# Every second tile's neighbour sum of two graph-attention layers moved from VectorE to TensorE

## The chip, the cores and the metric

The kernel runs on one core of one Trainium2 chip. The metric is the device time of one execution in microseconds (us), as the median of several runs. The core has five engines with instruction streams of their own, which meet only at semaphores: TensorE (matmuls into PSUM), VectorE, ScalarE, GpSimd and SyncE; the last three also issue DMAs.

## The reference, cut to what matters

Four graph-attention layers over 4096 nodes of 256 features. Each normalises its input, projects it, and replaces each node by a softmax-weighted sum over its neighbours, plus a residual. The graph is a 4096x4096 0/1 matrix with few ones in a row. Layers 0 and 1:

```python
h = jnp.maximum(_layernorm(x), 0.0)            # layer 0
Wh = (h @ W).reshape(n, 4, 64)
e = leaky_relu(s_i[:, None, :] + s_j[None, :, :], 0.2)
alpha = softmax(where(adj == 0, -inf, e), axis=1)
x = x + elu(einsum('ijh,jhd->ihd', alpha, Wh))
...
h = jnp.maximum(_layernorm(x), 0.0)            # layer 1, one head
hW = h @ W
e = leaky_relu(s1[:, None] + s2[None, :], 0.01)
x = x + hW + softmax(where(adj > 0, e, NEG_INF), axis=1) @ h
```

Layer 2 is like layer 0 without the elu and with a bias; layer 3 is attention with queries, keys and values on the same graph.

## The kernel before, in words

A first stage, some 260 us long, reads the adjacency matrix, turns it into a list of neighbours for each node, sorts the nodes by degree, and projects layer 0. From then on the kernel is sparse. The 4096 nodes are 32 tiles of 128. A tile has `KS` neighbour slots, 3 to 23 for the sorted tiles, and the tuple `ORDER` says in which order they are worked on; tile n below is the n-th in that order. With the node itself a tile has r = `KS[ORDER[n]] + 1` rows of 256 floats in each of the 128 partitions. In the order of work the even tiles 0, 2, ... 30 have 6, 7, 8, 8, 7, 13, 10, 24, 15, 11, 14, 12, 13, 12, 11 and 10 rows, the odd ones 4 to 11.

A layer L goes through its 32 tiles, all engines at once, each in the order in which its own stream is written:

- GpSimd (`gp_gather`, L754) gathers the neighbours' rows from the layer's table in DRAM into a ring in SBUF (`s_ring`), one indirect DMA for each slot: 276 in a layer. Before the gathers of tile n it waits until tiles 0 to n-4 have been summed and their place in the ring is free (`L.after`, semaphore `agg`). SyncE loads the nodes' own rows (`sp_own`).
- VectorE (`vec_layer`) scores a tile (`vec_ahead`: `vec_scores` L1252 to L1256, in layer 0 also L1297), normalises the softmax (`vec_normal`, L1283 and L1291), multiplies the rows by their weights in place (`vec_weigh`, L1339), sums them (`vec_sum`, L1355, output `s_y`), adds the result to the residual x (`vec_finish`, L1384 and L1386) and takes mean and variance of the new x (`vec_stats`, L1020 to L1025). `vec_apart` (L1398) adds layer 1's projection to x. It is written one tile ahead: tile n+1 is scored behind the sum of tile n and normalised behind tile n's statistics.
- ScalarE (`act_layer`) takes the exponentials of the scores (`act_exp`, L918, four heads in layer 0, one in layer 1), layer 0's elu (`act_below`, L926 and L928), the scale of the layer norm (`act_scale`), the normalised rows (`act_hidden`, L874), the copy of their transpose out of PSUM (`act_turned`, L883) and the next layer's table rows (`act_row`), which it also stores.
- TensorE (`pe_layer`) transposes the normalised rows (`pe_hidden`, L1512) and projects them for the next layer (`pe_project`, L1540).

A layer's gathers start when the table that the layer before makes is stored in full: the last tile's sum, residual, statistics, projection and store stand between two layers' gathers. The weights of layers 2 and 3 are prepared on VectorE once, behind tile 16 of layers 0 and 1 (`vec_weights`).

Of the kernel before, what the change touches and what calls it, by code (L numbers as in the profile page):

```python
# [15 lines left out]
D = 256  # L16
T = N // P
# [6 lines left out]
KS = (23, 14, 13, 12, 12, 11, 11, 10, 10, 10, 9, 9, 9, 9, 8, 8, 8, 8, 8, 7, 7, 7, 7, 6, 6, 6, 6, 5, 5, 5, 4, 3)  # L24
ORDER = (29, 31, 23, 25, 20, 21, 19, 28, 24, 26, 3, 27, 12, 30, 0, 22, 1, 18, 7, 9, 2, 15, 6, 16, 4, 17, 5, 14, 8, 10, 11, 13)
# [3 lines left out]
SPARED = 3  # L29
# [21 lines left out]
LAYERS = [Layer(0, 4, 0.2, 1e30), Layer(1, 1, 0.01, 9e15), Layer(2, 4, 0.2, 1e9), Layer(3, 4, None, None)]  # L51
# [399 lines left out]
class Sparse:  # L451
# [6 lines left out]
    def __init__(self, nc, ctx, io, ps):  # L458
        self.io, self.ps = io, ps
        sem = lambda n: ctx.enter_context(nc.semaphore("s_" + n))  # L460
# [203 lines left out]
    def sp_own(self, e, L, n):  # L664

        if L.after[n + 1]:
            e.wait_ge(self.agg, T * L.n + L.after[n + 1])
        src = self.pair(self.pay_d if L.n == 0 else self.tab_d[L.n][0:N, :], n)
        a = D if L.n == 0 else 0
        own = [L.at[m] + KS[ORDER[m]] * L.slot for m in (n, n + 1)]  # L670
        self.sp_dma(e, self.both(own[0], own[1], L.mine), src[:, :, a:a + L.mine], self.own_sem(n))
        if L.n == 3:
            self.sp_dma(e, self.both(own[0] + L.slot, own[1] + L.slot, D), self.pair(self.q_d, n), self.own_sem(n))
# [72 lines left out]
    def gp_gather(self, e, L, n):  # L746
        t = ORDER[n]
        g = self.rows(L, n)
        if L.n == 0:
            e.wait_ge(self.listed, 4 - t // 8)  # L750
        if L.after[n]:
            e.wait_ge(self.agg, T * L.n + L.after[n])
        for k in range(KS[t]):
            e.indirect_dma_start(g[:, k, 0:L.row], None, self.tab_d[L.n],  # L754
                                 bass.IndirectOffsetOnAxis(ap=self.idx[:, t, k:k + 1], axis=0)).then_inc(self.gat[n % 8], 16)
# [165 lines left out]

    def act_below(self, e, n):

        y, em = self.y[:, n % 2, :], self.em[:, n % 2, :]
        e.wait_ge(self.agg, n + 1)
        e.activation(em, y, ACT.Relu, scale=-1.0).then_inc(self.ex_in)  # L926
        e.wait_ge(self.ex_in, n + 1)
        e.activation(em, em, ACT.Exp, scale=-1.0).then_inc(self.ex_out)  # L928
# [20 lines left out]
    def act_layer(self, e, L):  # L949
        l = L.n + 1  # L950
        if L.n in (0, 3):
            e.preload_act_table_set("natural_log_exp_and_others")
        if l == 4:
            self.act_query(e, 0)
            self.act_query(e, 1)
        self.act_exp(e, L, 0)
        for n in range(T):
            if l == 4:
                self.act_spare(e, n)
                if n + 1 < T:  # L960
                    self.act_exp(e, L, n + 1)
                if n + 2 < T:
                    self.act_query(e, n + 2)
                continue
            if l == 1:
                self.act_below(e, n)
            if n + 2 < T:
                self.act_exp(e, L, n + 1)
            self.act_scale(e, l, n)
            self.act_hidden(e, l, n)  # L970
            if n + 2 == T:
                self.act_exp(e, L, n + 1)
# [375 lines left out]
    def vec_sum(self, e, L, n):  # L1348

        g, y, k = self.rows(L, n), self.y[:, n % 2, :], KS[ORDER[n]] + 1  # L1350
        e.wait_ge(self.weighed, T * L.n + n + 1)
        if L.n == 3:
            self.vec_sum3(e, n)
        else:
            e.tensor_reduce(y, g[:, :, 0:D].rearrange("p k d -> p d k"), AX, ALU.add).then_inc(self.agg)  # L1355
        e.wait_ge(self.agg, T * L.n + n + 1)

    def vec_sum3(self, e, n):

# [17 lines left out]
    def vec_finish(self, e, L, n):  # L1377

        vs, t = self.vs, ORDER[n]
        x, y = self.xs[:, t, :], self.y[:, n % 2, :]  # L1380
        if L.n == 0:
            e.wait_ge(self.xs_in[t // 4], 16)
            e.wait_ge(self.ex_out, n + 1)
            e.scalar_tensor_tensor(x, y, 0.0, x, ALU.max, ALU.add).then_inc(self.v)  # L1384
            e.wait_ge(self.v, vs.up())
            e.scalar_tensor_tensor(x, self.em[:, n % 2, :], -1.0, x, ALU.add, ALU.add).then_inc(self.x_new)  # L1386
        elif L.n == 1:
            e.wait_ge(self.normal, T * L.n + n + 1)
# [22 lines left out]
    def vec_layer(self, e, L):  # L1411
        l = L.n + 1
        if L.n == 0:
            self.vec_lists(e)
        if L.n == 1:
            e.wait_ge(self.hw_ok, T)
        if L.n == 2:
            self.vec_symmetric(e)
        self.vec_ahead(e, L, 0)
        self.vec_normal(e, L, 0)  # L1420
        for n in range(T):
            last = n + 2 >= T
# [92 lines left out]
    def pe_project(self, e, l, n):  # L1515
# [26 lines left out]
            x = e.matmul(o[:, 0:cols], self.ones[0:1, :], bx[0:1, 0:cols], start=False, stop=True)  # L1542
        x.then_inc(self.projected)

    def pe_layer(self, e, L):
        if L.n == 2:
            e.wait_ge(self.missed_ok, 1)
            e.matmul(self.bank(6, 0, 1)[0:1, :], self.missed[:, 0:1], self.ones[:, 0:1], start=True,
                     stop=True).then_inc(self.met_sum)
            e.wait_ge(self.sym_ok, 1)  # L1550
        if L.n < 3:
            for n in range(T):
                self.pe_hidden(e, L.n + 1, n)
                self.pe_project(e, L.n + 1, n)

# [125 lines left out]
```

## Time and profile before

| | |
|---|---|
| median of 3 runs | 1817.11 us (1815.76 to 1820.87) |
| the profiled execution | 1815.47 us, its span 1813.7 us |
| busy share of the span | VectorE 82%, GpSimd 62%, ScalarE 29%, TensorE 28% |
| gathers, L754 | 1104, 950 ns each |
| VectorE sums, L1355 | 96 in layers 0 to 2, 430.4 us, 4483 ns each |
| VectorE weighing, L1339 | 96, 260.5 us, 2714 ns each |
| granted TensorE clock | 0.555 of 2.4 GHz over the span |

The span is the time from the first instruction to the last on the core. The shares are averages over stages with different limits: a stage is read by what its engines wait for. A granted clock of 0.50 is the level of 1.2 GHz, 1.00 that of 2.4 GHz. Ends of matmuls are modelled, so two matmuls that overlap in the rows show their pace by their starts.

### The profile page before, as it was taken

The page shows a single profiled execution, that of the slowest core. Times are in us where ns is not written, and L with a number is a line of the kernel's source. Part 1 is how long each engine was busy: PE and PEld are TensorE (multiplying, and loading weights), DVE is VectorE, ACT ScalarE, POOL GpSimd, SP SyncE. Part 2 cuts the span into 40 slices and gives each one's busy share as a digit, 9 for nine tenths or more (in the row PEclk, how much of TensorE's full clock was granted, in tenths as well). Part 3 has the DMA queues.
Part 4 walks back from the last instruction along what each step waited for, and adds up shares of the span by engine and source line. Part 5 has one row for each costly group of instructions (what it writes and reads, how often), then busy time and mean ns, then how long its engine had stood idle before and what let it go on. Part 6 is the DMA issues. An engine that isn't in the chain of part 4 may idle for free.

```text
span 1813.7 us, 11165 instructions
## 1 busy us (share of the span) xinstructions
PE 516.6 (28%) x2091; PEld 265.4 (15%) x2092; DVE 1495.7 (82%) x2358; ACT 521.5 (29%) x2035; POOL 1116.6 (62%) x1201
## 2 busy tenths in 40 slices
PE   4763102321122235313333375255552000000000
PEld 3551101110111112101111122122220000000000
DVE  3769938978999969769988698598884996999996
ACT  3330003432333223212222243133232442233332
POOL 1000167777777367777776577777763777577772
PEclk8775555555555555555555577566665555555555
DMA  9999669555444245554444365555545777577771
GB/s 351 387 393 387 208 239 207 142 121 129 130 131 131 65 141 139 142 117 131 135 133 113 99 178 156 132 161 148 156 141 168 241 234 225 166 233 216 234 231 57
DMA packets 169075, 328.52 MB, mean 181 GB/s; under 512 B 37790, under 2 KB 80807, under 8 KB 169000
## 3 DMA queue, kind: packets, MB, share of 16 engines
q0 software_dynamic: 65920, 197.88, 40.0%
q1 hardware_dynamic: 81320, 104.47, 17.1%
q10 hardware_dynamic: 21760, 25.40, 4.1%
q14 instruction: 56, 0.46, 0.1%
q8 instruction: 19, 0.31, 0.1%
HBM read 288.94 MB, written 38.72 MB: 181 GB/s over the span
## 4 chain that ended last, share of the span: by engine, by line
POOL 34%; DVE 33%; issue 24%; DMA 4%; SPq 2%; ACT 1%; PE 1%; POOLq 0%; ACTq 0%; DVEq 0%
POOL s_ring L754 32%; DVE s_y L1355 8%; DVE s_ring L1339 5%; DVE s_sc L1269 4%; DVE s_ring L1267 4%; DVE s_y L1367 3%; DMA s_ring<-s_tab,s_idx 2%; SPq L609 2%; POOL s_pay L743 2%; DVE ps L1364 1%; DVE s_stat L1020 1%; DMA s_adj<-in_adj_dram 1%; DVE s_xs L1386 1%; DVE s_xs L1391 1%; DVE s_xs L1384 1%
## 5 line engine op out<-in xcount | busy, mean ns | idle before, releaser
L754 POOL DMA_INDIRECT s_ring<-s_tab,s_idx x1104 | 1048.7, 950 | 434.7 <-issue 363.3
L1355 DVE TENSOR_REDUCE s_y<-s_ring 128x256 f32<-128x1792 f32 (+9 forms) x96 | 430.4, 4483 | 3.3
L1339 DVE TENSOR_TENSOR s_ring<-s_ring,ps 128x1792 f32<-128x1792 f32 (+9 forms) x96 | 260.5, 2714 | 2.3
L918 ACT ACTIVATE s_pr<-s_sc,s_least 128x9 f32<-128x9 f32 (+12 forms) x384 | 114.0, 299 | 436.6 <-DVE s_least L1256 260.0
L743 POOL DMA_INDIRECT s_pay<-s_pay_t,s_rank_i x32 | 31.6, 987 | 221.3 <-DVE s_rank_i L1130 211.8
L1512 PE MATMUL ps<-s_ident,s_hb 128*128 128x128 f32 x128 | 41.5, 424 | 366.3 <-ACT s_hb L874 344.0
L1540 PE MATMUL ps<-s_wx,s_hT 128*128 128x258 f32 (+1 forms) x256 | 134.8, 682 | 31.6 <-ACT s_hT L883 30.6
L1532 PE MATMUL ps<-s_wx,s_hT 128*128 128x512 f32 x128 | 113.7, 1041 | 34.4 <-ACT s_hT L883 33.9
L1252 DVE SCALAR_TENSOR_TENSOR s_sc<-s_ring 128x28 f32<-128x28 f32 (+18 forms) x96 | 18.2, 189 | 122.4 <-DMA s_ring<-s_tab,s_idx 120.1
L1267 DVE TENSOR_TENSOR s_ring<-s_ring,ps 128x2304 f32<-128x2304 f32 (+12 forms) x32 | 86.9, 2716 | 38.8 <-DMA s_ring<-s_tab,s_idx 36.3
L938 ACT ACTIVATE s_ring<-s_ring,s_pr 128x64 f32<-128x64 f32 x384 | 95.1, 333 | 75.0 <-DVE s_pr L1287 75.0
L1512 PE MATMUL ps<-s_ident,s_tb 128*128 128x128 f32 x64 | 22.1, 448 | 296.2 <-ACT s_tb L893 240.2
L1269 DVE TENSOR_REDUCE s_sc<-s_ring 128x36 f32<-128x2304 f32 (+12 forms) x32 | 87.0, 2720 | 1.1
L1540 PEld LDWEIGHTS ps<-s_wx,s_hT 128*128 128x128 f32 x256 | 75.1, 323 | 69.7 <-ACT s_hT L883 55.4
L1512 PEld LDWEIGHTS ps<-s_ident,s_hb 128*128 128x128 f32 x128 | 17.6, 193 | 395.8 <-ACT s_hb L874 373.1
L918 ACT ACTIVATION_READ_ACCUMULATOR s_pr<-s_sc,s_least 128x1 f32 x384 | 71.6, 187 | 0.0
L918 ACT ACTIVATE ps<-s_sc,s_least 128x9 f32<-128x9 f32 (+12 forms) x32 | 8.7, 271 | 214.2 <-DVE s_least L1256 214.2
L1367 DVE TENSOR_REDUCE s_y<-ps 128x256 f32<-128x2560 f32 (+8 forms) x32 | 65.1, 2033 | 1.1
L1346 DVE TENSOR_TENSOR ps<-s_ring,ps 128x2304 f32<-128x2304 f32 (+9 forms) x38 | 62.7, 1650 | 1.3
L926 ACT ACTIVATE s_em<-s_y 128x256 f32<-128x256 f32 x32 | 13.3, 416 | 175.3 <-DVE s_y L1355 175.3
L1512 PEld LDWEIGHTS ps<-s_ident,s_tb 128*128 128x128 f32 x64 | 9.3, 204 | 318.9 <-ACT s_tb L874 318.9
L883 ACT ACTIVATE s_hT<-ps 128x256 f32<-128x256 f32 x96 | 36.9, 384 | 55.9 <-PE ps L1512 39.6
(173 smaller groups left out, 1226.3 us busy)
## 6 DMA issues: line engine op xcount, KB each, us to landing
s_adj<-in_adj_dram SPq DMA_DIRECT2D x32, 2048.0 KB, 20.2
s_ring<-s_tab,s_idx POOLq DMA_INDIRECT x1104, 3.0
s_tab<-s_tb ACTq DMA_DIRECT2D x16, 512.0 KB, 3.3
s_ring<-s_tab SPq DMA_DIRECT2D x16, 512.0 KB, 4.7
s_ring<-s_pay SPq DMA_DIRECT2D x16, 264.0 KB, 3.1
s_tab<-s_tb ACTq DMA_DIRECT2D x16, 264.0 KB, 2.7
s_ring<-s_tab SPq DMA_DIRECT2D x16, 264.0 KB, 3.2
s_tab<-s_pay_t ACTq DMA_DIRECT2D x16, 260.0 KB, 7.0
```

What stands on the lines that cost most here:

```text
L743: e.indirect_dma_start(self.pay_d, bass.IndirectOffsetOnAxis(ap=self.rank_i[:, t:t + 1], axis=0), self.pay[:, t, :], None).then_inc(self.s ...
L754: e.indirect_dma_start(g[:, k, 0:L.row], None, self.tab_d[L.n], bass.IndirectOffsetOnAxis(ap=self.idx[:, t, k:k + 1], axis=0)).then_inc(se ...
L918: m = e.activation(p[:, :, h], s[:, :, h], ACT.Exp, bias=self.least[:, j, h:h + 1], scale=-1.0, accum_out=self.total[:, j, h:h + 1])
L938: m = e.activation(v, v, ACT.Copy, scale=p[:, k, h:h + 1])
L1267: e.tensor_tensor(keys, keys, wide(self.bank(self.told_bank(n), 0, D), 1, k + 1), ALU.mult).then_inc(self.v)
L1269: e.tensor_reduce(s, keys.rearrange("p k (h d) -> p k h d", h=4), AX, ALU.add).then_inc(self.v)
L1339: e.tensor_tensor(g, g, wide(p, 3, L.hd), ALU.mult).then_inc(self.weighed)
L1355: e.tensor_reduce(y, g[:, :, 0:D].rearrange("p k d -> p d k"), AX, ALU.add).then_inc(self.agg)
L1367: e.tensor_reduce(y, over(self.product(0, b - SPARED + 1)), AX, ALU.add).then_inc(self.agg if b == k else self.v)
L1512: x = e.transpose(self.bank(self.turn_bank(n), P * k, P), h[:, P * k:P * k + P], self.ident[:])
L1532: e.matmul(o, self.hT[:, j, k, :], wx[:, k, D:3 * D], start=(k == 0), stop=False)
L1540: x = e.matmul(o[:, 0:cols], self.hT[:, j, k, :], wx[:, k, 0:cols], start=(k == 0), stop=(k == 1 and l == 1))
```

## The change

In layers 0 and 1 the even tiles are no longer summed by VectorE's L1355. TensorE multiplies each of the tile's weighed rows by the unit matrix and accumulates them in PSUM bank 1 (`pe_sum`), and VectorE and ScalarE read the sum from there (`sum_of`). The odd tiles are summed as before. The streams are written anew around it. On VectorE an even tile is weighed, then the next tile is scored, normalised and weighed, and only then the even tile's residual and statistics are done; the odd tile's sum stands behind them. On TensorE the sum of tile n+1 stands ahead of the transposes of the odd tile n. On ScalarE an even tile's iteration begins with the exponentials of the tile after it. Waits for a sum are split in two semaphores, `added` for TensorE's sums and `agg` for VectorE's. Preparing the next weights moves from tile 16 to tile 17. Layers 2 and 3 are not changed.

```diff
+    def by_tensor(self, L, n):
+        return L.n < 2 and n % 2 == 0
...
+    def sum_of(self, L, n):
+        if self.by_tensor(L, n):
+            return self.bank(4 + n % 2 if L.n == 3 else 1, 0, D)
+        return self.y[:, n % 2, :]
...
     def gp_gather(self, e, L, n):
...
         if L.after[n]:
-            e.wait_ge(self.agg, T * L.n + L.after[n])
+            self.wait_sums(e, L, L.after[n])
...
     def act_layer(self, e, L):
...
+            if l < 3 and n % 2 == 0:
+                self.act_exp(e, L, n + 1)
             if l == 1:
                 self.act_below(e, n)
-            if n + 2 < T:
+            if n + 2 < T and (l == 3 or n % 2):
                 self.act_exp(e, L, n + 1)
             self.act_scale(e, l, n)
             self.act_hidden(e, l, n)
-            if n + 2 == T:
+            if n + 2 == T and l == 3:
                 self.act_exp(e, L, n + 1)
...
     def vec_layer(self, e, L):
...
             self.vec_weigh(e, L, n)
...
+            if L.n < 2 and n % 2 == 0:
+                self.vec_ahead(e, L, n + 1)
+                self.vec_normal(e, L, n + 1)
+                continue
+            if L.n < 2:
+                self.vec_sum(e, L, n - 1)
+                self.vec_finish(e, L, n - 1)
+                self.vec_stats(e, l, n - 1)
             self.vec_sum(e, L, n)
...
+    def pe_sum(self, e, L, n):
+        k, g, spared = KS[ORDER[n]] + 1, self.rows(L, n), SPARED if L.n == 3 else 0
+        a = D if L.n == 3 else 0
+        e.wait_ge(self.weighed, T * L.n + n + 1)
+        if n > 1:
+            e.wait_ge(self.x_new, T * L.n + n - 1)
+        for m in range(spared, k):
+            x = e.matmul(self.sum_of(L, n), self.ident[:], g[:, m, a:a + D], start=(m == spared), stop=(m == k - 1 and not spared))
...
+        x.then_inc(self.added)
...
     def pe_layer(self, e, L):
...
             for n in range(T):
+                if L.n < 2 and n == 0:
+                    self.pe_sum(e, L, 0)
+                if L.n < 2 and n % 2 and n + 1 < T:
+                    self.pe_sum(e, L, n + 1)
                 self.pe_hidden(e, L.n + 1, n)
                 self.pe_project(e, L.n + 1, n)
```

`sp_own` has the same split wait as `gp_gather`. For an even tile `vec_sum` only waits for `added`.

What this makes of the streams is shown at layer 0's tile 10, of 13 rows, and tile 11, of 6. VectorE before: the weighing of tile 10 (L1339, 13x256), its sum, the scores of tile 11, then tile 10's residual and statistics and tile 11's normalisation.

```order
L1339 TENSOR_TENSOR s_ring<-s_ring,ps 128x13x256
L1355 TENSOR_REDUCE s_y<-s_ring 128x256
L1252 SCALAR_TENSOR_TENSOR s_sc<-s_ring 128x24
L1254 SCALAR_TENSOR_TENSOR s_sc<-s_sc 128x24
L1256 TENSOR_REDUCE s_least<-s_sc 128x4
L1297 CAST s_idx<-s_ring 128x5
L1398 TENSOR_TENSOR s_xs<-s_xs,ps 128x256
L1384 SCALAR_TENSOR_TENSOR s_xs<-s_y,s_xs 128x256
L1386 SCALAR_TENSOR_TENSOR s_xs<-s_em,s_xs 128x256
```

VectorE now, from the same weighing on (L1374; the changed file's lines are numbered anew): tile 11 is scored, normalised (L1318, L1326) and weighed at once, then comes tile 10's residual (L1419, from PSUM) and statistics, then the sum of tile 11 (L1390).

```order
L1374 TENSOR_TENSOR s_ring<-s_ring,ps 128x13x256
L1287 SCALAR_TENSOR_TENSOR s_sc<-s_ring 128x24
L1289 SCALAR_TENSOR_TENSOR s_sc<-s_sc 128x24
L1291 TENSOR_REDUCE s_least<-s_sc 128x4
L1332 CAST s_idx<-s_ring 128x5
L1318 RECIPROCAL s_total<-s_total 128x4
L1326 TENSOR_TENSOR ps<-s_pr,s_total 128x24
L1374 TENSOR_TENSOR s_ring<-s_ring,ps 128x6x256
L1419 SCALAR_TENSOR_TENSOR s_xs<-ps,s_xs 128x256
L1421 SCALAR_TENSOR_TENSOR s_xs<-s_em,s_xs 128x256
```

The reciprocal L1318, which reads ScalarE's exponentials of tile 11, now follows the scores of tile 11 directly. TensorE now, at the same place: the projection of tile 8, the sum of tile 10 (L1598, 13 matmuls), the transposes and projection of tile 9, then the transposes of tile 10. Before, the transposes and projections stood there (as L1512 and L1540) without L1598.

```order
L1585 MATMUL ps<-s_wx,s_hT 128x258 x2
L1598 MATMUL ps<-s_ring,s_ident 128x256 x13
L1557 MATMUL ps<-s_ident,s_tb 128x128 x2
L1585 MATMUL ps<-s_wx,s_hT 128x258 x2
L1557 MATMUL ps<-s_ident,s_tb 128x128 x2
```

The transposes of tile 9 moved behind the sum of tile 10. ScalarE now, at the same place: the normalised rows of tile 9 (L907), the table row of tile 8, the copy of tile 9's transpose (L916), the exponentials of tile 11 (L951, four heads), and layer 0's elu of tile 10 (L959, from PSUM).

```order
L907 ACTIVATE s_tb<-s_xs,s_stat 128x256
L926 ACTIVATE s_tb<-ps 128x2
L916 ACTIVATE s_hT<-ps 128x256
L951 ACTIVATE s_pr,s_total<-s_sc,s_least 128x6 x4
L959 ACTIVATE s_em<-ps 128x256
```

The exponentials of tile 11 still stand behind the copy of tile 9's transpose, but no longer behind the elu of tile 10.

## Rows read from the trace of the kernel before

**Rows 1.** GpSimd in time order, gathers: start, duration, operation, idle before it

```profile
264.35 0.98 POOL L754 DMA_INDIRECT s_ring<-s_tab,s_idx  x1 [5.69 <-DVE s_idx L1237]
...
374.86 0.94 POOL L754 DMA_INDIRECT s_ring<-s_tab,s_idx  x1 [0.30 <-issue]
...
402.44 0.95 POOL L754 DMA_INDIRECT s_ring<-s_tab,s_idx  x1 [0.30 <-issue]
...
609.63 0.95 POOL L754 DMA_INDIRECT s_ring<-s_tab,s_idx  x1 [0.30 <-issue]
642.43 0.94 POOL L754 DMA_INDIRECT s_ring<-s_tab,s_idx  x1 [31.85 <-issue]
...
987.51 0.95 POOL L754 DMA_INDIRECT s_ring<-s_tab,s_idx  x1 [0.30 <-issue]
```

**Rows 2.** Busy time by stage, layers 0 and 1: PE, PEld, DVE, ACT, POOL; PEclk

```profile
280.00:622.00 342.00, 83.27 (x180) 43.92 (x180) 314.70 (x436) 117.28 (x485) 250.46 (x264) 0.50 0.54 131
643.00:987.00 344.00, 119.08 (x240) 58.81 (x240) 287.18 (x373) 73.53 (x241) 260.52 (x275) 0.50 0.52 136
```

**Rows 3.** VectorE in time order, layer 0, tile 10's sum and tile 14's scores

```profile
366.51 6.10 DVE L1355 TENSOR_REDUCE s_y<-s_ring 128x256 f32<-128x3328 f32 x1
...
411.77 0.26 DVE L1252 SCALAR_TENSOR_TENSOR s_sc<-s_ring 128x96 f32<-128x96 f32 x1 [13.59 <-DMA s_ring<-s_tab,s_idx]
```

**Rows 4.** VectorE in time order, layer 0, tile 29 of ten rows

```profile
600.07 2.82 DVE L1339 TENSOR_TENSOR s_ring<-s_ring,ps 128x2560 f32<-128x2560 f32 x1
602.92 4.72 DVE L1355 TENSOR_REDUCE s_y<-s_ring 128x256 f32<-128x2560 f32 x1
607.68 0.20 DVE L1252 SCALAR_TENSOR_TENSOR s_sc<-s_ring 128x40 f32<-128x40 f32 x1
...
608.36 0.41 DVE L1398 TENSOR_TENSOR s_xs<-s_xs,ps 128x256 f32<-128x256 f32 x1
608.69 0.42 DVE L1384 SCALAR_TENSOR_TENSOR s_xs<-s_y,s_xs 128x256 f32<-128x256 f32 x1
...
610.35 0.17 DVE L1283 RECIPROCAL s_total<-s_total 128x4 f32<-128x4 f32 x1
...
610.80 2.82 DVE L1339 TENSOR_TENSOR s_ring<-s_ring,ps 128x2560 f32<-128x2560 f32 x1
```

**Rows 5.** TensorE in time order, layer 0: a projection's matmuls, a tile's transposes

```profile
438.19 0.80 PE L1540 MATMUL ps<-s_wx,s_hT 128*128 128x258 f32 x1 [0.47 <-ACT s_hT L883]
...
439.20 0.64 PE L1540 MATMUL ps<-s_wx,s_hT 128*128 128x258 f32 x1
439.64 0.64 PE L1540 MATMUL ps<-s_wx,s_hT 128*128 128x258 f32 x1
...
611.82 0.69 PE L1512 MATMUL ps<-s_ident,s_tb 128*128 128x128 f32 x2 [7.48 <-ACT s_tb L893]
```

**Rows 6.** ScalarE in time order, layer 0: first and last of eight exponential instructions, transpose copy

```profile
608.45 0.30 ACT L918 ACTIVATE s_pr<-s_sc,s_least 128x10 f32<-128x10 f32 x1
...
609.53 0.18 ACT L918 ACTIVATION_READ_ACCUMULATOR s_pr<-s_sc,s_least 128x1 f32 x1
...
612.55 0.38 ACT L883 ACTIVATE s_hT<-ps 128x256 f32<-128x256 f32 x1 [0.72 <-PE ps L1512]
```

**Rows 7.** Busy time in stretches of layer 2's TensorE bursts, columns as Rows 2

```profile
1068.52:1075.35 6.83, 6.36 (x10) 2.73 (x11) 6.59 (x9) 2.13 (x10) 5.04 (x6) 0.50 0.42 114
1075.35:1078.76 3.41, 1.04 (x5) 0.29 (x3) 3.18 (x5) 2.27 (x9) 2.76 (x3) 1.00 0.42 110
1079.18:1082.17 2.99, 2.99 (x4) 1.18 (x4) 2.85 (x6) 0.75 (x5) 2.38 (x3) 0.50 1.00 312
```

**Rows 8.** VectorE in time order, end of layer 0: tile 31

```profile
621.05 0.20 DVE L1252 SCALAR_TENSOR_TENSOR s_sc<-s_ring 128x40 f32<-128x40 f32 x1
...
626.98 4.72 DVE L1355 TENSOR_REDUCE s_y<-s_ring 128x256 f32<-128x2560 f32 x1
```

**Rows 9.** VectorE in time order, end of layer 1: tile 31

```profile
990.91 0.17 DVE L1252 SCALAR_TENSOR_TENSOR s_sc<-s_ring 128x10 f32<-128x10 f32 x1 [0.46 <-DMA s_ring<-s_tab,s_idx]
```

More of the change, by code:

```diff
@@ L482, in __init__ @@
         self.weighed, self.shared, self.spared, self.agg = sem("weighed"), sem("shared"), sem("spared"), sem("agg")
+        self.added = sem("added")
         self.ex_in, self.ex_out, self.x_new, self.out = sem("ex_in"), sem("ex_out"), sem("x_new"), sem("out")
@@ L591, in weight_bank, with sums, wait_sums, wait_sum @@
         return self.bank(0, 128 * (n % 2), k * H).rearrange("p (k h) -> p k h", h=H)
+    def by_tensor(self, L, n):
+        return L.n < 2 and n % 2 == 0
+    def sums(self, L, c):
+        mine = [sum(self.by_tensor(M, m) for m in range(T)) for M in LAYERS[0:L.n]]
+        p = sum(mine) + sum(self.by_tensor(L, m) for m in range(c))
+        return p, T * L.n + c - p
+    def wait_sums(self, e, L, c):
+        p, v = self.sums(L, c)
+        if p:
+            e.wait_ge(self.added, p)
+        if v:
+            e.wait_ge(self.agg, v)
+    def wait_sum(self, e, L, n):
+        p, v = self.sums(L, n + 1)
+        if self.by_tensor(L, n):
+            e.wait_ge(self.added, p)
+        else:
+            e.wait_ge(self.agg, v)
+    def sum_of(self, L, n):
+        if self.by_tensor(L, n):
+            return self.bank(4 + n % 2 if L.n == 3 else 1, 0, D)
+        return self.y[:, n % 2, :]
     def product(self, a, n):
@@ L666, in sp_own @@
         if L.after[n + 1]:
-            e.wait_ge(self.agg, T * L.n + L.after[n + 1])
+            self.wait_sums(e, L, L.after[n + 1])
         src = self.pair(self.pay_d if L.n == 0 else self.tab_d[L.n][0:N, :], n)
@@ L922, in act_below @@
     def act_below(self, e, n):
-        y, em = self.y[:, n % 2, :], self.em[:, n % 2, :]
-        e.wait_ge(self.agg, n + 1)
+        y, em = self.sum_of(LAYERS[0], n), self.em[:, n % 2, :]
+        self.wait_sum(e, LAYERS[0], n)
         e.activation(em, y, ACT.Relu, scale=-1.0).then_inc(self.ex_in)
@@ L1353, in vec_sum @@
             self.vec_sum3(e, n)
-        else:
+        elif not self.by_tensor(L, n):
             e.tensor_reduce(y, g[:, :, 0:D].rearrange("p k d -> p d k"), AX, ALU.add).then_inc(self.agg)
-        e.wait_ge(self.agg, T * L.n + n + 1)
+        self.wait_sum(e, L, n)
     def vec_sum3(self, e, n):
@@ L1379, in vec_finish @@
         vs, t = self.vs, ORDER[n]
-        x, y = self.xs[:, t, :], self.y[:, n % 2, :]
+        x, y = self.xs[:, t, :], self.sum_of(L, n)
         if L.n == 0:
@@ L1425, in vec_layer @@
                 self.vec_ahead(e, L, n + 1)
+            if L.n < 2 and n % 2 == 0:
[6 more added lines that the diff above has]
+                self.vec_stats(e, l, n - 1)
             self.vec_sum(e, L, n)
-            if L.n < 3 and not last:
+            if L.n < 3 and (not last or L.n < 2 and n + 1 < T):
                 self.vec_ahead(e, L, n + 1)
+            if L.n == 0 and n > 3:
+                self.vec_apart(e, n - 4)
             if L.n == 0 and n > 2:
@@ L1437, in vec_layer @@
                 self.vec_normal(e, L, n + 1)
-            if L.n < 2 and n == T // 2:
+            if L.n < 2 and n == T // 2 + 1:
                 self.vec_weights(e, LAYERS[L.n + 2])
@@ L1543, in pe_project @@
         x.then_inc(self.projected)
+    def pe_sum(self, e, L, n):
[6 more added lines that the diff above has]
+            x = e.matmul(self.sum_of(L, n), self.ident[:], g[:, m, a:a + D], start=(m == spared), stop=(m == k - 1 and not spared))
+        if spared:
+            e.wait_ge(self.spared, n + 1)
+        for m in range(spared):
+            x = e.matmul(self.sum_of(L, n), self.ident[:], g[:, m, a:a + D], start=False, stop=(m == spared - 1))
+        x.then_inc(self.added)
     def pe_layer(self, e, L):
```

## Prediction

> **What bounds the kernel now.** I read the order of time on GpSimd first. The gathers of layer 0 run from 264.35 to 610.58 and those of layer 1 from 642.43 to 988.46 [rows 1]: 276 each, one per 1.25 us, and between two of them there is never more than the 0.30 us that every gather has ahead of it. So GpSimd waits for nobody inside a layer. A layer lasts 276 x 1.25 = 345 us, and to this comes the way from the last gather to the next layer's first, 31.9 us behind layer 0. VectorE's saved time can shorten only that way; but if VectorE falls back, GpSimd waits for room in the ring, or the way grows.
>
> The busy time by stage says how near VectorE is to that: 314.7 of 342 us in layer 0, 287.2 of 344 in layer 1, with TensorE at 83 and 119 us and at the 1.2 GHz level throughout [rows 2]. In layer 0 VectorE is behind: it scores tile 31 at 621.05 [rows 8], 10.5 us after that tile's last gather was issued. It was level only at tile 14, where it waited 13.59 us for 23 gathers [rows 3]. In layer 1 it waits for the gathers to the end [rows 9]. So the two layers must be reckoned apart, and layer 0 decides.
>
> **What is removed.** Sixteen sums a layer: 4.72 us for ten rows [rows 4], 0.47 us a row. The even tiles have 181 rows, 11.3 in the mean, so 5.3 us a pair of tiles leave VectorE.
>
> **What is added.** TensorE does not work beside VectorE's next step here, and the order of the streams shows why. VectorE can normalise the odd tile only with ScalarE's exponentials. These stand behind the copy of the transpose of the odd tile before; that transpose now stands behind the sum on TensorE; and the sum waits for the weighing of the even tile. So from the end of an even tile's weighing VectorE waits for:
>
> - the sum. Matmuls of 258 columns start 0.43 us apart at the 1.2 GHz level, with 0.58 before the second [rows 5]: 0.16 + 0.43r for r rows, weight loads included, since each of these has its own;
> - two transposes, 0.69 [rows 5]; their copy, 0.38; four exponentials, 608.45 to 609.71, 1.26 [rows 6]; four hand-overs like the 0.04 from the transposes' end (612.51) to the copy [rows 5, 6], 0.2.
>
> Together 2.7 + 0.43r. Beside it lies only the scoring of the odd tile, 607.68 to 608.36, 0.7 us [rows 4]. Against the 0.47r removed, a pair changes by 2.7 - 0.7 - 0.04r = **2.0 - 0.04r**: VectorE is not relieved but some 1.5 us a pair later. The rest moves without price: residual, statistics and the two L1398 of a pair are the same instructions in another place, the elu (now behind the exponentials) lies beside the odd tile's weighing, and preparing the weights is only one tile later. For TensorE reading the ring and for VectorE reading the sum in PSUM I take nothing: L1398 reads PSUM in 0.41, L1384 SBUF in 0.42 [rows 4]. The first pair has no transpose to wait for, and VectorE waits for gathers there anyway.
>
> **Layer 0, up to tile 14.** Pairs 2/3 to 8/9 have even tiles of 7, 8, 8 and 7 rows: 4 x 2.0 - 0.04 x 30 = 6.8 us. So late is the sum of tile 10, for which the gathers of tile 14 wait. Its slack: the sum ended at 372.61 [rows 3], the gather started at 374.86 [rows 1], less the regular 0.30: 1.95. GpSimd waits 6.8 - 1.95 = **4.9 us**. VectorE's wait at tile 14 takes up its own delay, but not this one.
>
> **Layer 0, from tile 14.** Eight pairs with 112 rows: 16 - 0.04 x 112 = 11.5 us, at the 1.2 GHz level. VectorE no longer waits for gathers there, so its delays add up. But the clock can rise inside such a burst. In layer 2 the rows show a burst of matmuls whose first 6.83 us were granted 0.50 and the next stretch 1.00, and another with 2.99 us at 0.50 before it rose [rows 7]. I let the first 5 us of each sum with its transposes (0.85 + 0.43r) run at the low level, between these two, and halve the rest, as 2.4 GHz is twice 1.2. That gives back 3.1 us for the 24 rows of tile 14, 1.15 for 15 rows, 0.95 for 14, 0.7 for 13, 0.5 for each 12 and 0.3 for each 11: 7.5 in all. Left: **4.0 us**.
>
> **Last pair.** From the weighing of tile 30 to the sum of tile 31 it was 610.80 to 626.98 [rows 4, 8], 16.2 us, since tile 31 was scored behind tile 30's statistics. Now: weighing 2.82, wait 7.0, normalising 0.45, weighing 2.82, residual and statistics of tile 30 1.66 (608.69 to 610.35) [rows 4]: 14.8. **-1.4 us**.
>
> **Layer 1.** One head instead of four saves 0.9 us of the wait, its scoring has two instructions more, and VectorE waits for gathers anyway: within a pair nothing. At its end VectorE waits for tile 31's gathers [rows 9], and then tile 30's residual and statistics, which were done before, stand in the way: 1.66 less one instruction of 0.46, **+1.2 us**.
>
> **Sum.** 4.9 + 4.0 - 1.4 + 1.2 = +8.7 us on the profiled 1815.5, so 1824.2; on the median of 1817.1, **1825.8 us**.
>
> **Rivals.** *The chip gives the sums the full clock early.* The Trainium skill, "TensorE: Matmul & The Clock Gate", Part 1, says that the throttled clock is the default and that activity lifts it; the rise inside the bursts [rows 7] agrees, and denser sums would then cost half. With 3 us at the low level in place of 5, each of eight pairs gets 1 us more and the short ones before tile 14 some 0.5: VectorE is hardly later, 1815 to 1820, no change. What speaks against it is that layers 0 and 1 never left 0.50 [rows 2], and that TensorE idles before each sum.
>
> *Faster.* If a row cost under about 0.3 us from the first matmul on, VectorE would be at the gathers' heels at tile 31. Their last is issued at 610.58; in layer 1 the scores start 2.4 us behind that (988.46 to 990.91) [rows 1, 9], so here at 613.0. With 7.0 us to the sum of tile 31 (0.7, 1.3, 0.45, 2.82, 1.66) that stands at 620, where it was at 626.98: -7.0, and with layer 1's +1.2, 1811.3. This is the most that can be gained, as long as a gather takes 1.25 us.
>
> *Weight loads do not overlap.* If each matmul waits 0.33 us for its own load of the unit matrix, 175 rows cost 58 us in layer 0, and layer 1's idle time hides most there: about 1880. The 0.43 us per matmul with changing weights [rows 5] speaks against it.
>
> *Gathers get quicker without the sums.* The Trainium skill, "SBUF — State Buffer", on its two separate sides, says that an operation of VectorE that holds the port pair it shares with GpSimd keeps GpSimd from writing descriptors. Fewer sums would then free the gathers. But a gather takes 0.95 us while VectorE is idle (402.44) and 0.94 while it works (374.86) [rows 1, 3]; 0.01 x 552 would be 5 us less, 1820.
>
> **How the numbers follow.** Forecast 0.64, early clock 0.18, faster 0.07, weight loads 0.05, quicker gathers 0.02, others 0.04. The likeliest case itself reaches from 1819 (clock after 4 us) to 1833 (clock never rises: +16). To leave out no more than 2 in 10 I add the early clock: 1813 to 1834. A measurement of this kernel tells about 0.3%, 5.5 us, from no change: slower (over 1822.6) is the forecast but for its low end, and the weight loads, 0.63; same 0.31; faster 0.06, as even its case stands at that edge.
>
> **What the profile of the changed kernel would show.** Right: in layer 0 the reciprocal of each odd tile idles about 2 + 0.43r us for ScalarE's exponentials; TensorE's sums run 0.43 us a row at 0.50, long ones partly at 1.00; GpSimd waits 4 to 5 us before tile 14's gathers; the weighing of tile 30 starts near 619.7 (610.80 + 8.9); layer 1's first gather starts near 650; layer 1 still lasts 345 us from first to last gather. Wrong, if VectorE is level with the gathers at layer 0's end, if the reciprocals do not wait, or if GpSimd waits in layer 1.

## The result and the profile after

The changed kernel takes 1858.84 us in the median of 8 runs (1854.98 to 1861.85), the kernel before 1816.26 in 8 runs beside it: ratio 1.0232, 95% interval 1.0219 to 1.0244, slower by 42.6 us. The forecast was 1825.8, with a range to 1834: the sign was right, the size was not. The profiled execution took 1861.47 us, its span is 1859.7 us, 46.0 longer than before.

GpSimd in time order shows where the time lies (start, duration, operation, idle before it), as [rows 1] did: the first gather of layer 0, a wait before tile 14, the last gather of layer 0, the first and the last of layer 1, and the first of layer 2.

```profile
265.98 0.98 POOL L787 DMA_INDIRECT s_ring<-s_tab,s_idx  x1 [5.84 <-DVE s_idx L1272]
...
388.96 0.95 POOL L787 DMA_INDIRECT s_ring<-s_tab,s_idx  x1 [5.93 <-issue]
...
630.43 0.95 POOL L787 DMA_INDIRECT s_ring<-s_tab,s_idx  x1 [0.30 <-issue]
678.68 0.94 POOL L787 DMA_INDIRECT s_ring<-s_tab,s_idx  x1 [47.31 <-issue]
...
1023.97 0.94 POOL L787 DMA_INDIRECT s_ring<-s_tab,s_idx  x1 [0.30 <-issue]
1054.22 0.94 POOL L787 DMA_INDIRECT s_ring<-s_tab,s_idx  x1 [29.30 <-DMA s_tab<-s_tb]
```

From layer 0's first gather to layer 1's it is 412.7 us, where it was 378.1: **+34.6**. Of this, 15.5 are the way behind the last gather (47.31 against 31.85), and the other 19.1 are waits of GpSimd inside the layer, 5.93 the longest. From layer 1's first gather to layer 2's it is 375.5 against 367.7, **+7.8**, of which 7.6 lie behind the last gather: from first to last it is still 346 us. Layer 2's first gather in the kernel before:

```profile
1010.16 0.94 POOL L754 DMA_INDIRECT s_ring<-s_tab,s_idx  x1 [21.70 <-DMA s_tab<-s_tb]
```

The 1.6 us by which layer 0's first gather comes later (265.98 against 264.35) are no part of the loss, since that gather starts between 263.5 and 266.4 over all the versions below, which share the stage in front.

The busy time by stage (PE, PEld, DVE, ACT, POOL; PEclk) answers to [rows 2]; the last two stretches are the sum of tile 26 of layer 0, split where its clock rises:

```profile
280.00:651.00 371.00, 170.02 (x517) 121.94 (x518) 228.42 (x415) 112.87 (x478) 251.52 (x265) 0.66 0.50 122
689.00:1026.00 337.00, 198.00 (x574) 133.80 (x574) 205.55 (x351) 71.25 (x238) 254.57 (x268) 0.67 0.51 133
600.30:605.79 5.49, 5.49 (x13) 4.42 (x14) 0.55 (x4) 0.00 (x0) 4.05 (x5) 0.50 0.38 109
605.79:608.07 2.28, 2.28 (x13) 2.00 (x12) 0.00 (x0) 0.00 (x0) 0.94 (x1) 1.00 0.40 112
```

VectorE has 86 us less to do in layer 0 (228.42 against 314.70) and the layer is longer. What it waits for stands in the same pair of tiles, 26 (12 rows) and 27 (9 rows). VectorE in time order (in it and below, brackets give the idle time and what ended it), beside [rows 4]:

```profile
596.90 3.35 DVE L1374 TENSOR_TENSOR s_ring<-s_ring,ps 128x3072 f32<-128x3072 f32 x1
...
600.76 0.16 DVE L1332 CAST s_idx<-s_ring 128x8 int32<-128x8 f32 x1
610.28 0.18 DVE L1318 RECIPROCAL s_total<-s_total 128x4 f32<-128x4 f32 x1 [9.36 <-ACT s_pr L951]
```

TensorE in time order, beside [rows 5]:

```profile
600.30 8.14 PE L1598 MATMUL ps<-s_ring,s_ident 128*128 128x256 f32 x24 [6.54 <-DVE s_ring L1374]
608.28 0.38 PE L1557 MATMUL ps<-s_ident,s_tb 128*128 128x128 f32 x2
```

ScalarE in time order, beside [rows 6]:

```profile
608.70 0.38 ACT L916 ACTIVATE s_hT<-ps 128x256 f32<-128x256 f32 x1 [10.78 <-PE ps L1557]
608.98 0.30 ACT L951 ACTIVATE s_pr<-s_sc,s_least 128x9 f32<-128x9 f32 x1
...
610.05 0.19 ACT L951 ACTIVATION_READ_ACCUMULATOR s_pr<-s_sc,s_least 128x1 f32 x1
```

The links are those of the prediction, in its order: weighing, sum, transposes, copy, exponentials, reciprocal. But the sum of **12 rows is 24 records** of TensorE, not 12. Thirteen of them start in 5.49 us at the 1.2 GHz level, 0.42 apart, and the others follow 0.21 apart once the granted clock is 1.00. A row so costs 0.85 us at the low level and 0.43 at the high one. The Trainium skill, "FP8 and Floating Point Precision", section "TensorE Precision Notes", says that a true fp32 product takes four passes through the array. The trace agrees: 0.85 us at 1.2 GHz are some 1020 cycles, four for each of the 256 columns.

VectorE's groups in layer 0 (busy time, mean ns of one | idle time before, and what ended it):

```profile
L1419 DVE SCALAR_TENSOR_TENSOR s_xs<-ps,s_xs 128x256 f32<-128x256 f32 x16 | 6.7, 418 | 2.3 <-ACT s_em L961 2.3
L1287 DVE SCALAR_TENSOR_TENSOR s_sc<-s_ring 128x36 f32<-128x36 f32 (+13 forms) x33 | 6.6, 200 | 31.7 <-DMA s_ring<-s_tab,s_idx 31.2
L1318 DVE RECIPROCAL s_total<-s_total 128x4 f32<-128x4 f32 x32 | 5.5, 173 | 128.1 <-ACT s_pr L951 128.1
```

The same two groups of the kernel before:

```profile
L1252 DVE SCALAR_TENSOR_TENSOR s_sc<-s_ring 128x36 f32<-128x36 f32 (+13 forms) x33 | 6.5, 198 | 35.3 <-DMA s_ring<-s_tab,s_idx 34.4
L1283 DVE RECIPROCAL s_total<-s_total 128x4 f32<-128x4 f32 x32 | 5.4, 168 | 3.1 <-ACT s_pr L918 3.1
```

These account for layer 0. The reciprocals wait 125.0 us more, the 181 rows taken off at 0.47 give back 85, the waits for gathers are 3.6 shorter: +36, and layer 1's first gather is 36.3 later (678.68 against 642.43), the 1.6 us ahead of layer 0 included.

The end of layer 0, tile 31, in VectorE's order, beside [rows 8]: its scores are 29.3 us later, its sum 36.3.

```profile
650.38 0.19 DVE L1287 SCALAR_TENSOR_TENSOR s_sc<-s_ring 128x40 f32<-128x40 f32 x1
...
658.44 0.18 DVE L1318 RECIPROCAL s_total<-s_total 128x4 f32<-128x4 f32 x1 [7.29 <-ACT s_pr L951]
...
663.29 4.73 DVE L1390 TENSOR_REDUCE s_y<-s_ring 128x256 f32<-128x2560 f32 x1
```

The end of layer 1, tile 31, beside [rows 9]:

```profile
1027.37 0.17 DVE L1287 SCALAR_TENSOR_TENSOR s_sc<-s_ring 128x10 f32<-128x10 f32 x1 [0.87 <-DMA s_ring<-s_tab,s_idx]
...
1034.99 0.16 DVE L1316 RECIPROCAL s_share<-s_total 128x1 f32<-128x1 f32 x1 [6.40 <-ACT ps L951]
```

VectorE still scores this tile as soon as its gathers are in, and then waits 6.40 us for the exponentials, because the sum of tile 30 stands ahead of them.

### The profile page after: what moved, and what is told of

Same layout as the page of the kernel before. It is cut to its first block, busy times and chain, and to the rows that moved or that the text cites. A ratio compares the mean times of both kernels' runs of the same rounds, so it can differ in the third digit from the quotient of the medians.

```text
span 1859.7 us, 12781 instructions
## 1 busy us (share of the span) xinstructions
PE 693.7 (37%) x2815; PEld 431.3 (23%) x2816; DVE 1327.7 (71%) x2326; ACT 517.8 (28%) x2035; POOL 1116.8 (60%) x1201
## 4 chain that ended last, share of the span: by engine, by line
DVE 32%; POOL 25%; issue 23%; PE 10%; DMA 4%; ACT 3%; SPq 2%; POOLq 0%; DVEq 0%; ACTq 0%
POOL s_ring L787 23%; PE ps L1598 9%; DVE s_ring L1374 6%; DVE s_y L1390 5%; DVE s_sc L1304 4%; DVE s_ring L1302 4%; DVE s_y L1402 3%; DMA s_ring<-s_tab,s_idx 2%; SPq L642 2%; POOL s_pay L776 2%; DVE ps L1399 1%; DVE s_stat L1055 1%; ACT s_pr L951 1%; DMA s_adj<-in_adj_dram 1%; DVE s_xs L1421 1%
## 5 line engine op out<-in xcount | busy, mean ns | idle before, releaser
L1598 PE MATMUL ps<-s_ring,s_ident 128*128 128x256 f32 x724 | 233.5, 496 | 229.1 <-DVE s_ring L1374 229.1
L1390 DVE TENSOR_REDUCE s_y<-s_ring 128x256 f32<-128x2304 f32 (+12 forms) x64 | 264.3, 4130 | 1.1
L1374 DVE TENSOR_TENSOR s_ring<-s_ring,ps 128x1792 f32<-128x1792 f32 (+9 forms) x96 | 260.5, 2714 | 2.3
L1598 PEld LDWEIGHTS ps<-s_ring,s_ident 128*128 128x128 f32 x724 | 183.9, 259 | 288.8 <-DVE s_ring L1374 252.0
L951 ACT ACTIVATE s_pr<-s_sc,s_least 128x9 f32<-128x9 f32 (+12 forms) x384 | 114.1, 300 | 433.8 <-DVE s_least L1291 256.3
L916 ACT ACTIVATE s_hT<-ps 128x256 f32<-128x256 f32 x96 | 36.9, 384 | 336.6 <-PE ps L1557 320.7
L1577 PE MATMUL ps<-s_wx,s_hT 128*128 128x512 f32 x128 | 108.9, 1000 | 34.5 <-ACT s_hT L916 34.0
L1585 PE MATMUL ps<-s_wx,s_hT 128*128 128x258 f32 (+1 forms) x256 | 106.0, 554 | 31.4 <-ACT s_hT L916 30.3
L1318 DVE RECIPROCAL s_total<-s_total 128x4 f32<-128x4 f32 x96 | 16.9, 176 | 139.5 <-ACT s_pr L951 136.0
L1557 PE MATMUL ps<-s_ident,s_hb 128*128 128x128 f32 x128 | 35.9, 374 | 206.6 <-ACT s_hb L907 184.3
L1316 DVE RECIPROCAL s_share<-s_total 128x1 f32<-128x1 f32 x32 | 5.1, 159 | 107.8 <-ACT ps L951 107.8
L1585 PEld LDWEIGHTS ps<-s_wx,s_hT 128*128 128x128 f32 x256 | 60.2, 260 | 59.8 <-ACT s_hT L916 49.6
L889 ACT ACTIVATE s_stat<-s_stat 128x1 f32<-128x1 f32 x96 | 27.8, 289 | 166.1 <-DVE s_stat L1058 166.1
L951 ACT ACTIVATION_READ_ACCUMULATOR s_pr<-s_sc,s_least 128x1 f32 x384 | 71.8, 187 | 0.0
```

The costliest lines, as they stand in the source:

```text
L951: m = e.activation(p[:, :, h], s[:, :, h], ACT.Exp, bias=self.least[:, j, h:h + 1], scale=-1.0, accum_out=self.total[:, j, h:h + 1])
L1374: e.tensor_tensor(g, g, wide(p, 3, L.hd), ALU.mult).then_inc(self.weighed)
L1577: e.matmul(o, self.hT[:, j, k, :], wx[:, k, D:3 * D], start=(k == 0), stop=False)
L1585: x = e.matmul(o[:, 0:cols], self.hT[:, j, k, :], wx[:, k, 0:cols], start=(k == 0), stop=(k == 1 and l == 1))
L1598: x = e.matmul(self.sum_of(L, n), self.ident[:], g[:, m, a:a + D], start=(m == spared), stop=(m == k - 1 and not spared))
```

## Experiments

The theory (A) was that the chain from the sum to the exponentials lies on VectorE's path, and that its sum is twice as dear as forecast. Eight kernels asked whether it is the sum's price, the link, or the mere order, what the price hangs on, in which layer it is paid, and what can be had.

**Half the rows.** TensorE leaves out every second row of a sum.

```diff
-        for m in range(spared, k):
-            x = e.matmul(..., start=(m == spared), stop=(m == k - 1 and not spared))
+        for m in range(0, k, 2):
+            x = e.matmul(..., start=(m == 0), stop=(m + 2 >= k))
```

> The changed kernel, but TensorE sums only every second row of an even tile (the other rows are left out of the sum), so that a sum costs half; order and waits are as in the change. Theory A (the mis-sized term is the price of a row: each row is two matmul records of 0.43 us, 0.85 us a row at 1.2 GHz, and all of it lies on VectorE's path): the sum then costs about 0.43 us a row, as the prediction had it, so about its 1825.8 us, between 1818 and 1834. Rival B (the chain's fixed parts, the transposes, the copy and the hand-overs, are what is dearer than thought): hardly less than the changed kernel's 1859, above 1848.

Measured: 1815.97 us, ratio 1.0007 (0.9998 to 1.0017). Rival B fell, and the time came out 2 us under A's range. The reciprocals of layer 0:

```profile
L1318 DVE RECIPROCAL s_total<-s_total 128x4 f32<-128x4 f32 x32 | 5.5, 173 | 94.5 <-ACT s_pr L951 94.5
```

With 84 rows fewer ahead of the waits they idle 33.6 us less, 0.40 a row: the rows that were left out would mostly have run at the high level. Half the rows at twice the price should have given the forecast's +8.7 us; it was +1.3. Of these 7.4 us, 6 are in the waits, 92 in place of 98 (worked out below). The sums are not the reason: those of tiles 2 to 30 took 71.5 us together, each from its start to the transposes behind it, where the forecast's terms give 2.4 + 75 - 7.5 = 70. The other links of the chain were smaller: at tile 27 above it is 2.0 us from the transposes to the reciprocal (608.28 to 610.28), where the prediction had 2.5 (0.69 + 0.38 + 1.26 + 0.2). The rest stays open.

**Half the columns.** All matmuls stay, but the rows between the first and the last have 128 columns.

```diff
         for m in range(spared, k):
-            x = e.matmul(self.sum_of(L, n), self.ident[:], g[:, m, a:a + D], ...)
+            w = D if m in (spared, k - 1) else P
+            x = e.matmul(self.sum_of(L, n)[:, 0:w], self.ident[:], g[:, m, a:a + w], ...)
```

> Every matmul of the sums stays, but only the first and the last row of a tile have all 256 columns; of the rows between, 149 of 181 in a layer, only the first 128 columns are summed (the other half is left out of the result). It asks what the price of a row hangs on. Theory A (the price is one of columns: 4 cycles a column, 0.85 us for 256 at 1.2 GHz): as if 74 rows fewer, at the 0.47 us a row that leaving out 84 rows gave, 35 us less: 1820 to 1830. Rival G (the price is one of instructions, a fixed time or the load of the unit matrix for each): no gain, 1850 to 1862.

Measured: 1822.68 us, ratio 1.0052 (1.0035 to 1.0069): A's range, and G fell. (The 0.47 us a row in that expectation should have been the 0.40 above.) The sum of tile 30, ten rows, in TensorE's order, and the same stretch in the busy times:

```profile
619.19 5.49 PE L1599 MATMUL ps<-s_ring,s_ident 128*128 128x256 f32 x20 [6.37 <-DVE s_ring L1374]
```

```profile
619.19:624.47 5.28, 5.28 (x20) 4.82 (x21) 0.56 (x4) 0.00 (x0) 0.00 (x0) 0.50 0.00 0
```

The records are still two a row. Four of 256 columns at 0.42 are 1.7 us, the other 16 share 3.6: 0.22 each at the low level, about half of 0.42. So the price is one of columns; the load of the unit matrix in front of every record does not show even here.

**Transposes first.** On TensorE the odd tile's transposes and projection stand ahead of the next sum.

```diff
-                if L.n < 2 and n % 2 and n + 1 < T:
-                    self.pe_sum(e, L, n + 1)
                 self.pe_hidden(e, L.n + 1, n)
                 self.pe_project(e, L.n + 1, n)
+                if L.n < 2 and n % 2 and n + 1 < T:
+                    self.pe_sum(e, L, n + 1)
```

> The changed kernel, but TensorE transposes and projects the odd tile before it sums the even tile after it; the same work in another order. Theory A with the order (the sum delays VectorE only because the transposes, the copy and so the exponentials stand behind it): the exponentials are free, VectorE waits for the sum itself only at the even tile's residual, behind the odd tile's weighing; some 4 us a pair come back and the kernel ends between 1812 and 1828. Rival C (the sum is simply slower than what VectorE has to do, wherever it stands): above 1845.

Measured: 1811.55 us, ratio 0.9986 (0.9977 to 0.9996), just under the expected 1812. All of the loss is gone, with every matmul of the sums still there. VectorE's groups in layer 0:

```profile
L1419 DVE SCALAR_TENSOR_TENSOR s_xs<-ps,s_xs 128x256 f32<-128x256 f32 x16 | 6.8, 424 | 44.8 <-ACT s_em L961 44.8
...
L1318 DVE RECIPROCAL s_total<-s_total 128x4 f32<-128x4 f32 x32 | 5.5, 173 | 20.7 <-ACT s_pr L951 20.7
```

The reciprocals wait only for their exponentials now, and the sum is waited for one step later, by the even tile's residual: scoring, normalising and weighing of the odd tile lie beside it.

**Exponentials first.** The link is cut on ScalarE instead: the copy of the odd tile's transposes goes behind the next tile's exponentials and elu.

```diff
                 self.act_below(e, n)
...
+            if l < 3 and n % 2 == 0 and n:
+                self.act_turned(e, l, n - 1)
...
-            self.act_turned(e, l, n)
+            if l == 3 or n % 2 == 0 or n + 1 == T:
+                self.act_turned(e, l, n)
```

> The changed kernel, but ScalarE copies an odd tile's transpose behind the next exponentials and the elu, in place of ahead of them; TensorE keeps the sum ahead of the transposes. It cuts the chain at another link than the run with the transposes first. Theory A with the order: as there, 1812 to 1828. Rival C (the sum is too slow wherever it stands): above 1845.

Measured: 1811.03 us, ratio 0.9978 (0.9969 to 0.9988), a little under the expected range. TensorE keeps the order of the changed kernel here, so its order alone was not the loss; it was the link through ScalarE. The sums were no cheaper either: those of tiles 2 to 30 in layer 0 took 111.7 us together, each from its start to the transposes, against 107.9 in the changed kernel. VectorE's groups in layer 0 (lines are three further on):

```profile
L1422 DVE SCALAR_TENSOR_TENSOR s_xs<-ps,s_xs 128x256 f32<-128x256 f32 x16 | 6.8, 424 | 55.8 <-ACT s_em L961 55.8
...
L1321 DVE RECIPROCAL s_total<-s_total 128x4 f32<-128x4 f32 x32 | 5.5, 173 | 20.6 <-ACT s_pr L951 20.6
```

At the end of layer 0 VectorE is level with the gathers, as the prediction's rival "faster" described:

```profile
614.55 0.20 DVE L1290 SCALAR_TENSOR_TENSOR s_sc<-s_ring 128x40 f32<-128x40 f32 x1 [4.09 <-DMA s_ring<-s_tab,s_idx]
```

GpSimd's first gathers of layers 0, 1 and 2 in this version:

```profile
265.25 0.98 POOL L787 DMA_INDIRECT s_ring<-s_tab,s_idx  x1 [5.67 <-DVE s_idx L1275]
...
636.83 0.94 POOL L787 DMA_INDIRECT s_ring<-s_tab,s_idx  x1 [24.61 <-issue]
...
1005.12 0.94 POOL L787 DMA_INDIRECT s_ring<-s_tab,s_idx  x1 [22.80 <-DMA s_tab<-s_tb]
```

**The order alone.** VectorE sums every tile again, and the streams stay as the change wrote them.

```diff
     def by_tensor(self, L, n):
-        return L.n < 2 and n % 2 == 0
+        return False
...
     def pe_layer(self, e, L):
-                if L.n < 2 and n == 0:
-                    self.pe_sum(e, L, 0)
-                if L.n < 2 and n % 2 and n + 1 < T:
-                    self.pe_sum(e, L, n + 1)
```

> The order of the changed kernel on VectorE and ScalarE, but VectorE sums all tiles itself, the even one behind the weighing of the odd one; no sums on TensorE. It prices the new order by itself. Theory A: the exponentials lie bare behind the scores of the odd tile, about 1.4 us a pair, and at the end of layer 1 two sums stand behind the last weighing: +3 before tile 14, +11 behind it, -2 and +6 at the two ends, about 1835 (1826 to 1842). Rival D (the order costs nothing, all of the loss is the sum on TensorE): 1814 to 1820.

Measured: 1848.27 us, ratio 1.0191 (1.0174 to 1.0208). D fell, and A missed by 13 us. VectorE's groups in layer 0:

```profile
L1419 DVE SCALAR_TENSOR_TENSOR s_xs<-s_y,s_xs 128x256 f32<-128x256 f32 x32 | 13.6, 425 | 17.5 <-ACT s_em L961 17.5
...
L1318 DVE RECIPROCAL s_total<-s_total 128x4 f32<-128x4 f32 x32 | 5.5, 173 | 20.5 <-ACT s_pr L951 20.5
```

The second row was expected. The first was forgotten: with the residual right behind its own tile's sum, the elu on ScalarE has no cover, 1.03 us a pair. Before, these groups idled 3.1 and 1.6 us, so VectorE idles 33 us more, and the time is 33.6 longer. The order thus costs 34 us when nothing is taken off VectorE. Only the exponentials' share of it is in the changed kernel too, where the even residuals idle 2.3 us. In the changed kernel the sums taken off do not cover what their place in that order costs.

**One layer at a time.** In the two versions the whole change stands in layer 0, or in layer 1, alone (conditions `L.n < 2` become `L.n == 0` or `L.n == 1`, and so on ScalarE; the next weights are prepared behind tile 17 in both layers of both versions). The edit for layer 0 alone, in part:

```diff
     def by_tensor(self, L, n):
-        return L.n < 2 and n % 2 == 0
+        return L.n == 0 and n % 2 == 0
...
-            if l < 3 and n % 2 == 0:
+            if l == 1 and n % 2 == 0:
                 self.act_exp(e, L, n + 1)
```

> Layer 0 has the change in full, layer 1 is as before. Theory A (the pair's chain of sum, transposes, copy and exponentials costs time where VectorE has no idle time that it could fill, which is layer 0): from layer 0's first gather to layer 1's some 34 us longer than before, and 1 to 2 more ahead of it: 1848 to 1854. Rival E (both layers lose alike, as 181 rows are summed on TensorE in each): about half of the 42 us, 1835 to 1840.

> Layer 1 has the change in full, layer 0 is as before. Theory A: layer 1's gathers stay 345 us apart from first to last, its waits of 6 to 8 us a pair take the place of waits for gathers, and only its end is later, by some 8 us: 1821 to 1827, with layer 0 alone adding up to the whole change's +42. Rival E: 1835 to 1840.

Measured: layer 0 alone 1851.99 us, ratio 1.0203 (1.0186 to 1.022); layer 1 alone 1820.92, ratio 1.0033 (1.0019 to 1.0048), just under its range; the kernel before beside them 1814.94. That is +37.1 and +6.0, together +43.0 against the change's +42.6, so the two losses add up. E fell: the same number of rows costs six times as much where VectorE has no idle time to set against it. GpSimd's first gather of layers 1 and 2 with the change in layer 0 alone:

```profile
679.07 0.94 POOL L787 DMA_INDIRECT s_ring<-s_tab,s_idx  x1 [47.23 <-issue]
...
1047.01 0.94 POOL L787 DMA_INDIRECT s_ring<-s_tab,s_idx  x1 [21.68 <-DMA s_tab<-s_tb]
```

With it in layer 1 alone:

```profile
643.09 0.94 POOL L787 DMA_INDIRECT s_ring<-s_tab,s_idx  x1 [30.48 <-issue]
...
1016.49 0.94 POOL L787 DMA_INDIRECT s_ring<-s_tab,s_idx  x1 [27.48 <-DMA s_tab<-s_tb]
```

Layer 1 pays only on the way behind its last gather, 27.48 against 21.68.

**The odd tile's sum ahead.** To the version with the exponentials first, a further step: VectorE sums the odd tile before the even tile's residual, so that the residual need not wait.

```diff
+            self.vec_sum(e, L, n)
             if L.n < 2:
                 self.vec_sum(e, L, n - 1)
                 self.vec_finish(e, L, n - 1)
                 self.vec_stats(e, l, n - 1)
-            self.vec_sum(e, L, n)
```

> As the version with ScalarE's copy behind the exponentials, and VectorE takes its own sum of the odd tile ahead of the even tile's residual and statistics, so that these no longer wait for TensorE and the elu. Theory A (what is left there is bound by the gathers, two times 345 us): the residual's idle time, 56 us in that version, falls under 15, and the time by no more than 3 us, 1807 to 1811. Rival F (that idle time still lies on the path): it falls by 10 us or more, under 1802.

Measured: 1815.19 us, ratio 1.0003 (0.9993 to 1.0013). The even residuals idle 11.8 us as meant, but the time is 4 us longer than without this step; both theories missed. Its VectorE at the end of layer 0:

```profile
620.63 4.72 DVE L1393 TENSOR_REDUCE s_y<-s_ring 128x256 f32<-128x2560 f32 x1
625.39 0.42 DVE L1422 SCALAR_TENSOR_TENSOR s_xs<-ps,s_xs 128x256 f32<-128x256 f32 x1
...
630.49 0.43 DVE L1422 SCALAR_TENSOR_TENSOR s_xs<-s_y,s_xs 128x256 f32<-128x256 f32 x1 [2.69 <-ACT s_em L961]
```

ScalarE there:

```profile
627.88 0.60 ACT L907 ACTIVATE s_tb<-s_xs,s_stat 128x256 f32<-128x256 f32 x1
...
629.25 0.38 ACT L916 ACTIVATE s_hT<-ps 128x256 f32<-128x256 f32 x1 [0.72 <-PE ps L1560]
629.53 0.41 ACT L959 ACTIVATE s_em<-s_y 128x256 f32<-128x256 f32 x1
```

The elu of tile 31 (629.53) stands on ScalarE behind the normalised rows and the copy of tile 30. These now come only after the sum of tile 31, and no sum of VectorE lies beside them any more. The wait went from one residual to the other, and it sits on the way between two layers, which is what counts: 27.4 us there against 24.6 before this step, and 26.0 against 22.8 behind layer 1, where the order is the same.

## Why the prediction was right or wrong

**What bounds the kernel: right.** A gather took 950 ns in the mean before and after, layer 1 stayed 346 us from first to last gather with no wait of GpSimd, and the losses came where the prediction placed them: in GpSimd's waits for the ring and on the way between two layers.

**What is removed: right.** 181 rows at 0.47 us, 85 us of layer 0; VectorE's busy time fell by 86.

**What is added: the step that failed.** The chain was right link by link, and its term "0.16 + 0.43r for r rows" was mis-sized. It was taken from the distance of two records in [rows 5], as if each were a matmul. A row of 256 fp32 columns is two records, so it costs 0.85 us at the low level. This stood in the rows: a tile has two transposes and two matmuls of its projection, and [rows 2] counts 180 records on 30 tiles, six a tile; the streams shown with the change list the projection as x2, the trace as four. Reckoned with 2 + 0.43r and the forecast's 7.5 us for the clock, the odd tiles 3 to 31 should have idled 30 + 75 - 7.5 = 98 us (175 rows). They idled 126 (128.1 less the 2.5 of tiles 0 and 1). These 28 us are the error in layer 0, which lost 34.6 where 7.5 were forecast. The sums' term alone was further off: the fifteen sums of tiles 2 to 30 took 107.9 us, each from its start to the transposes behind it, where the forecast's terms give 70; the other links gave some 10 back. The half-rows version, with sums of 71.5 us, brings the waits to 92 and the time to +1.3 us.

**The other links: a little too high**, 2.5 against 2.0 us at tile 27: at the high level the transposes take 0.38 instead of 0.69, and the first exponential starts 0.28 behind the copy instead of 0.38.

**Clock: right in kind, its worth too small.** 5 us at the low level were assumed and 5.49 measured for tile 26; from the lengths of the fifteen sums, with 0.427 and 0.213 us a record, it was 3.3 to 5.9 us, 4.4 in the mean (an estimate). At 0.85 us a row, 175 rows would have taken 149 us; they took 107.9. So the rise gave back 41 us and not 7.5, as the sums were twice as long as forecast and more of each was left to halve. A row at the high level still costs what the forecast paid at the low one.

**Up to tile 14.** 4.9 us of waiting before tile 14's gathers were forecast: 5.6 beyond the regular 0.30 came there, but GpSimd had already waited before tiles 8, 9 and 10 (idle 1.17, 2.79 and 3.92 us), as the delays reached the ring earlier. Over the layer it lost 19.1 us in this way. **From tile 14** +4.0 was forecast: tile 30 is weighed at 647.65, not near 619.7, and layer 1's first gather starts at 678.68, not near 650. **Last pair**: -1.4 forecast, -0.5 measured (647.65 to 663.29 against 16.2).

**Layer 1: right within the pairs, a term left out at the end.** Within a pair nothing is lost, as forecast. Its end costs 5.8 to 7.8 us instead of 1.2, because tile 31's exponentials wait for the sum of tile 30, a wait that the prediction left out at this place. With the exponentials first the way behind the last gather is 22.80 us, 1.1 more than the 21.70 before, which is the forecast's 1.2.

**Rivals.** *Early clock* came in part: the low level lasted 4.4 us in the mean where it had 3. With 3 in every sum some 10 us more would have come back (half of 1.4 us, fifteen times, an estimate), a quarter of the loss. *Weight loads do not overlap* forecast 1880, nearest to the time, but for a cause that the half-columns version excludes: 0.22 us a record leaves no 0.33 for a load. *Gathers get quicker* is out: 950 ns both times, though 32 sums left VectorE. What that rival drew from the Trainium skill, "SBUF — State Buffer", section "SBUF: two separate sides", no run here shows.

*Faster* put the most that can be gained at 5.8 us, 1811.3. From layer 0's first gather to layer 2's the exponentials-first version takes 739.9 us where it was 745.8, 5.9 less, with VectorE level with the gathers at tile 31. So the rival's end state was right, but for another reason than the cheap row that it wanted: the order made the row's price harmless. In the medians 3.6 us of this are left, and 3.1 with the transposes first, against 1814.64 for the kernel before beside them; that both times lie near 1811.3 is in part luck, since the forecast started from 1817.1.

## What to carry to other kernels

Before pricing a matmul from a trace, divide its records by the instructions that the program issues: here an fp32 matmul shows as two, an fp32 transpose as one, and the unit-matrix sum of 256 fp32 columns cost TensorE 0.85 us a row at the low clock, against 0.47 us on VectorE. Work moved to an idle engine is free only if nothing that the loaded engine waits for stands behind it in any stream; here one copy on ScalarE, or two transposes on TensorE, put in front or behind decided some 46 us. And where gathers bound the layers, as here, what was left is a gain of some 0.2%.

## What the runs showed of the hardware

A matmul of fp32 in the sums left two records, each with its own load of the unit matrix, 0.42 us apart for 256 columns at the granted clock 0.50 and 0.21 at 1.00; with 128 columns it was 0.22 at 0.50. The time follows the columns down to that size, and the loads stayed hidden. The fp32 transposes left one record each (two in 0.69 us at 0.50).

How long a sum ran before the clock rose differed from sum to sum. In the half-columns version the sum of tile 30 ran its 5.28 us at 0.50 throughout. In the changed kernel the clock rose 5.49 us into the sum of tile 26, and 3.0 to 3.5 us into that of tile 30, though TensorE had idled 6.5 and 6.4 us before them. Tile 30's sum in two stretches, columns as in the busy times by stage above:

```profile
650.52:653.50 2.98, 2.98 (x7) 2.44 (x8) 0.56 (x4) 0.00 (x0) 0.00 (x0) 0.50 0.00 0
654.00:656.43 2.43, 2.43 (x13) 2.08 (x12) 0.00 (x0) 0.00 (x0) 0.00 (x0) 1.00 0.00 0
```
